# Edge stage of a graph network kernel: scatters without a limit, record buffers read in place, type counts added four tiles at a time

## What was changed

The scatter has no limit any more: the message table is longer (2^18 + 1024 rows), and each row that is not wanted gets an index of its own behind 2^18, by one more small operation on VectorE. Records have four buffers and stay in them until the last reader is done; the copies `late`, `srcs`, `here` and `kind` are gone, and VectorE writes `loc` and `typ` straight into their tables. The type counts of the four tiles of a group go into one window in PSUM, cleared by a small matmul, each at the column of its block, and VectorE adds the window in one operation instead of four. TensorE loads four more register values (the columns) for each group, VectorE loads one instead of four.

```diff
-    msgs = dram("messages_by_src_block", [E + P, MSG])
+    msgs = dram("messages_by_src_block", [int(AHEAD) + 2 * G * P, MSG])
...
-        counts = sb("counts", [P, NB * R])
+        counts = sb("counts", [P, (NB + G - 1) * R])
...
         def clear_window(e, window):
-            return e.matmul(window, onesb[0:1, :], zerob[0:1, 0:window.shape[-1]], start=True, stop=False, skip_group_check=True)
+            zeros = zerob[0:1, 0:math.prod(window.shape[1:])]
+            return e.matmul(window, onesb[0:1, :], zeros, start=True, stop=False, skip_group_check=True)
...
-            rec = [sb(f"rec{h}", [P, G, REC], c=c) for h in range(2)]
-            late = [sb(f"late{h}", [P, G, AUX], c=c) for h in range(2)]
+            rec = [sb(f"rec{b}", [P, G, REC], c=c) for b in range(DEEP)]
...
+            spare = sb("spare", [P, 2, G], c=c)
+            aside = sb("aside", [P, G], c=c)
...
-            ps_c = psum("ps_c", [P, G, R], c=c)
+            ps_c = psum("ps_c", [P, G * P], c=c)
+            sums = ps_c[:, :].rearrange("p (b r) -> p b r", r=P)[:, :, 0:R]
...
                 @block.vector
-                            e.tensor_tensor(here[h1][:, :], rec[h1][:, :, DST], blk_d[:, bass.ds(g1 * G, G)], ALU.subtract).then_inc(s_loc, 1)
+                            e.tensor_tensor(loc[:, tiles], rec[b1][:, :, DST], blk_d[:, tiles], ALU.subtract).then_inc(s_loc, 1)
...
-                                at = counts[:, bass.ds(block16[k], R)]
-                                e.tensor_tensor(at, at, ps_c[:, k, :], ALU.add).then_inc(s_cadd, 1)
+                            there = counts[:, bass.ds(block16, G * R)]
+                            e.tensor_tensor(there.rearrange("p (b r) -> p b r", r=R), there.rearrange("p (b r) -> p b r", r=R), sums, ALU.add)\
+                             .then_inc(s_cadd, 1)
...
-                        add_counts(3)
                         if last:
                             e.wait_ge(s_red, g0 + 1)
-                            e.tensor_scalar(pos[h0][:, :], posf[h0][:, :], AHEAD, None, ALU.add).then_inc(s_pos, 1)
+                            e.scalar_tensor_tensor(out=aside[:, :], in0=posf[h0][:, :], scalar=0.0, in1=spare[:, h0, :],
+                                                   op0=ALU.is_equal, op1=ALU.mult).then_inc(s_aside, 1)
+                            e.wait_ge(s_aside, g0 + 1)
+                            e.scalar_tensor_tensor(out=pos[h0][:, :], in0=posf[h0][:, :], scalar=AHEAD, in1=aside[:, :],
+                                                   op0=ALU.add, op1=ALU.add).then_inc(s_pos, 1)
...
                 @block.scalar
-                            e.activation(late[h1][:, :, :], rec[h1][:, :, WORDS:REC], ACT.Copy).then_inc(s_late, 1)
-                            e.activation(srcs[h][:, :, :], late[h][:, :, SRC - WORDS:SRC - WORDS + 1], ACT.Copy)\
-                             .then_inc(s_srcs, 1)
-                                                   scale=late[h][:, k, CUT - WORDS:CUT - WORDS + 1])
+                                                   scale=rec[b][:, k, CUT:CUT + 1])
-                            e.activation(loc[:, tiles], here[h1][:, :], ACT.Copy)
-                            e.activation(typ[:, tiles], kind[h1][:, :], ACT.Copy).then_inc(s_tab, 1)
...
                 @block.tensor
-                            wait(e, s_cadd, g * G)
+                            slot = slot_values(e, 0, g)
+                            wait(e, s_cadd, g)
+                            clear_window(e, sums)
                             for k in range(G):
-                                mm = e.matmul(ps_c[:, k, :], node[h][:, k, :], hott[h][:, k, :], start=True, stop=True)
+                                mm = e.matmul(ps_c[:, bass.ds(slot[k], R)], node[h][:, k, :], hott[h][:, k, :],
+                                              start=False, stop=True, skip_group_check=True)
                             mm.then_inc(s_c, 1)
...
                 @block.gpsimd
-                                in_=msg[h][:, k, :], in_offset=None, bounds_check=most, oob_is_err=False)\
+                                in_=msg[h][:, k, :], in_offset=None)\
                              .then_inc(s_msg[h], 16)
```

More of the change, by code:

```diff
@@ L1 @@
+import math
 from contextlib import ExitStack
@@ L57, in gnn_kernel @@
     GROUPS = T // G
+    DEEP = 4
     CH = 440 if T % 440 == 0 else T // 4
@@ L795, in gnn_kernel @@
         with messages, ExitStack() as c:
-            rec = [sb(f"rec{h}", [P, G, REC], c=c) for h in range(2)]
-            stacks = [rec[h][:, :, 0:WORDS].bitcast(BF16) for h in range(2)]
-            late = [sb(f"late{h}", [P, G, AUX], c=c) for h in range(2)]
+            rec = [sb(f"rec{b}", [P, G, REC], c=c) for b in range(DEEP)]
+            stacks = [rec[b][:, :, 0:WORDS].bitcast(BF16) for b in range(DEEP)]
             skey = [sb(f"skey{h}", [P, G], c=c) for h in range(2)]
-            here = [sb(f"here{h}", [P, G], c=c) for h in range(2)]
-            kind = [sb(f"kind{h}", [P, G], c=c) for h in range(2)]
             hot = [sb(f"hot{h}", [P, G, NB], BF16, c) for h in range(2)]
@@ L807, in gnn_kernel @@
             posf = [sb(f"posf{h}", [P, G], c=c) for h in range(2)]
-            srcs = [sb(f"srcs{h}", [P, G, 1], c=c) for h in range(2)]
             pos = [sb(f"pos{h}", [P, G], I32, c) for h in range(2)]
@@ L828, in gnn_kernel @@
             ps_n = psum("ps_n", [P, G, P], BF16, c)
-            ps_c = psum("ps_c", [P, G, R], c=c)
+            ps_c = psum("ps_c", [P, G * P], c=c)
+            sums = ps_c[:, :].rearrange("p (b r) -> p b r", r=P)[:, :, 0:R]
             s_w, s_set, s_parts = sem("weights_loaded", c), sem("constants_set", c), sem("weight_parts", c)
             s_stack = sem("weights_stacked", c)
-            s_rec = [sem(f"records_loaded{h}", c) for h in range(2)]
+            s_rec = [sem(f"records_loaded{b}", c) for b in range(DEEP)]
             s_msg = [sem(f"messages_stored{h}", c) for h in range(2)]
-            s_loc, s_typ, s_key, s_late = sem("local_dst", c), sem("types", c), sem("src_keys", c), sem("late_fields", c)
+            s_loc, s_typ, s_key = sem("local_dst", c), sem("types", c), sem("src_keys", c)
             s_hot, s_node, s_hott = sem("hot_built", c), sem("node_hot_built", c), sem("type_hot_built", c)
@@ L842, in gnn_kernel, with stored @@
             s_wp, s_m, s_tab = sem("filter2_product", c), sem("messages_ready", c), sem("tables_written", c)
-            s_src, s_srcs = sem("message_src", c), sem("src_kept", c)
+            s_src, s_spare, s_aside = sem("message_src", c), sem("spare_rows_set", c), sem("put_aside", c)
+            def stored(i, b):
+                return (2 * i + b // 2) * (16 * G)
             with nc.Block() as block:
@@ L858, in _, with group @@
                                     bparts[:, part, :].unsqueeze(1).broadcast_to([1, G, P])).then_inc(s_stack, 16)
[L860 to L865, removed]
+                    def group(g, i, b):
+                        wait(e, s_fp, g - DEEP + 1)
+                        wait(e, s_key, g - DEEP + 1)
+                        wait(e, s_typ, g - DEEP + 1)
+                        wait(e, s_tab, g - DEEP + 1)
+                        wait(e, s_hc, g - DEEP + 1)
+                        wait(e, s_src, g - DEEP + 1)
                         first = tile_values(e, 32, g * G, E)
                         for k in range(G):
-                            e.dma_start(rec[h][:, k, :], recs[bass.ds(first[k], P), :]).then_inc(s_rec[h], 16)
-                    halves(e, HALF_T, group)
+                            e.dma_start(rec[b][:, k, :], recs[bass.ds(first[k], P), :]).then_inc(s_rec[b], 16)
+                    rounds(e, GROUPS, DEEP, group)
                 @block.vector
@@ L887, in step @@
-                        if coming:
[L888 to L891, removed]
-                            e.tensor_tensor(here[h1][:, :], rec[h1][:, :, DST], blk_d[:, bass.ds(g1 * G, G)], ALU.subtract).then_inc(s_loc, 1)
-                            e.scalar_tensor_tensor(out=kind[h1][:, :], in0=rec[h1][:, :, SRC], scalar=-float(R),
-                                                   in1=rec[h1][:, :, ROW], op0=ALU.mult, op1=ALU.add).then_inc(s_typ, 1)
@@ L895, in step @@
-                        add_counts(0)
+                            g0, i0, b0 = last
+                            h0 = b0 % 2
+                            (block16,) = tile_values(e, 0, g0 * G, R * (NB - 1), 1)
+                        if coming:
+                            g1, i1, b1 = coming
+                            h1 = b1 % 2
+                            tiles = bass.ds(g1 * G, G)
+                            e.wait_ge(s_rec[b1], (16 * G) * (i1 + 1))
+                            e.tensor_tensor(loc[:, tiles], rec[b1][:, :, DST], blk_d[:, tiles], ALU.subtract).then_inc(s_loc, 1)
+                            e.scalar_tensor_tensor(out=typ[:, tiles], in0=rec[b1][:, :, SRC], scalar=-float(R),
```

(75 more changed lines are left out.)

## The computation

```python
def _L0_gnn_ref(x, f_ij, rcut_ij, idx_i, idx_j, ...):
    h = x @ W_in2f
    Wij = ssp(f_ij @ W_filt1 + b_filt1) @ W_filt2 + b_filt2      # one row per edge
    Wij = Wij * rcut_ij[:, None]
    x_ij = h[idx_j] * Wij                                        # the message
    agg = jax.ops.segment_sum(x_ij, idx_i, num_segments=n_atoms)
    return ssp(agg @ W_out1 + b_out1) @ W_out2 + b_out2

def _L1_gnn_ref(...):                                            # three layers of this
    seg = tgt * R + edge_type
    agg = segment_sum(x[src], seg, N * R).reshape(N, R, d)
    cnt = segment_sum(ones, seg, N * R).reshape(N, R, 1)         # counts by node and type
    agg = agg / clip(cnt, 1.0, None)
    out = einsum('nrd,rdo->no', agg, W_r) + x @ root_r + bias_r
```

## Where the time went without the edit

| what | value |
|---|---|
| time, median of 3 runs | 11715.76 us (11712.03 to 11723.79) |
| the profiled execution's own time | 11742.2 us |
| its span in the profile | 11740.4 us |
| GpSimd (POOL) busy over the span | 6886.3 us (59%) |
| VectorE (DVE) busy | 6808.4 us (58%) |
| TensorE (PE) matmuls busy | 7423.4 us (63%) |
| ScalarE (ACT) busy | 3928.2 us (33%) |
| first and last scatter of the edge stage start at | 1067.2 and 3377.4 us |

### Its profile

The page is one execution under the profiler, slowest core; times in us unless marked ns, Lnnn a source line. Parts: engine busy times, 40 slices in busy tenths (PEclk is TensorE's granted clock), DMA queues, the critical chain, the costliest instruction groups (busy, mean ns, idle before and its releaser), DMA issues. The chain is left out here.

```text
span 11740.4 us, 249594 instructions
## 1 busy us (share of the span) xinstructions
PE 7423.4 (63%) x41916; PEld 5387.3 (46%) x41917; DVE 6808.4 (58%) x20561; ACT 3928.2 (33%) x12334; POOL 6886.3 (59%) x7052
## 2 busy tenths in 40 slices
PE   0005989888889888777777766676666544444443
PEld 0004767776667633555555543444444333333333
DVE  7726777777779854666666653444444344444443
ACT  0155888888830033333333332222222200000000
POOL 0002777777730001777777766777777667777775
PEclk9999898999989989777777777667777755555555
DMA  0163333333347655344444354444444521111115
GB/s 15 49 195 83 75 75 75 75 76 75 75 101 188 153 195 201 97 98 97 98 97 97 97 87 99 101 101 102 100 102 101 89 53 52 52 51 52 52 52 81
DMA packets 1057683, 1090.20 MB, mean 93 GB/s; under 512 B 470848, under 2 KB 814249, under 8 KB 1044836
## 3 DMA queue, kind: packets, MB, share of 16 engines
q0 software_dynamic: 225280, 456.18, 19.4%
q1 hardware_dynamic: 705635, 575.33, 16.2%
q10 hardware_dynamic: 126720, 58.18, 2.0%
HBM read 567.09 MB, written 528.35 MB: 93 GB/s over the span
## 5 line engine op out<-in xcount | busy, mean ns | idle before, releaser
L1641 POOL DMA_INDIRECT got<-relation_products,idx x5280 | 5139.4, 973 | 3153.3 <-issue 1541.4
L1747 PE MATMUL ps_a<-hotw,got 128*128 128x128 f32 x10560 | 2390.0, 397 | 2825.8 <-DMA got<-relation_products,idx 2764.2
L1747 PEld LDWEIGHTS ps_a<-hotw,got 128*128 128x128 f32 x10560 | 2048.0, 289 | 3540.3 <-issue 1779.0
L1088 POOL DMA_INDIRECT messages_by_src_block<-msg,pos x1760 | 1743.7, 991 | 1630.6 <-ACT msg L998 1066.2
L1111 DVE TENSOR_TENSOR acc<-acc,ps_a 128x128 f32 x3520 | 1010.0, 287 | 2006.2 <-PE ps_a L1747 1594.9
L1738 PE MATMUL ps_y<-wl,hT 128*128 x1760 | 1407.3, 893 | 0.0
L1111 DVE TENSOR_TENSOR acc_odd<-acc_odd,ps_a 128x128 f32 x1760 | 505.0, 287 | 1253.5 <-PE ps_a L1747 953.2
L1655 DVE TENSOR_SCALAR hotw<-iota,loc,wgt 128x128 f32<-128x128 f32 x3520 | 1004.7, 357 | 183.3 <-issue 170.5
L1613 ACT ACTIVATE idx<-row 128x4 int32 (+1 forms) x1320 | 270.9, 205 | 2359.1 <-DMA got<-relation_products,idx 2329.3
L1602 ACT ACTIVATE yst<-ps_y 128x512 f32<-128x512 f32 x880 | 525.4, 597 | 501.3 <-issue 376.1
L1055 PE MATMUL ps_g<-hf,nodeT 128*128 x5280 | 654.8, 238 | 0.0
(11 more groups left out here) (234 smaller groups left out, 12505.7 us busy)
## 6 DMA issues: line engine op xcount, KB each, us to landing
relation_products<-yst SPq DMA_DIRECT2D x880, 256.0 KB
relation_products<-yst SPq DMA_DIRECT2D x100, 1024.0 KB, 3.9
got<-relation_products,idx POOLq DMA_INDIRECT x5280, 2.5
rec<-edges_by_dst_block SPq DMA_DIRECT2D x1760, 33.5 KB
msg<-messages_by_src_block SPq DMA_DIRECT2D x880, 64.5 KB, 2.0
msg<-messages_by_src_block ACTq DMA_DIRECT2D x880, 64.5 KB, 2.0
edges_by_dst_block<-rec SPq DMA_DIRECT2D x103, 536.0 KB, 3.5
messages_by_src_block<-msg,pos POOLq DMA_INDIRECT x1760
```

Of the source, the lines that this page charges most:

```text
L1088: e.indirect_dma_start(out=msgs, out_offset=bass.IndirectOffsetOnAxis(ap=pos[h][:, k:k + 1], axis=0), in_=msg[h][:, k, :], in_offset=None, ...
L1641: e.indirect_dma_start(out=got[h][:, k, :], out_offset=None, in_=yrows, in_offset=bass.IndirectOffsetOnAxis(ap=idx[h][:, k:k + 1], axis=0) ...
L1747: mm = e.matmul(ps_a[h][:, k, :], got[h][:, k, :], hotw[h][:, k, :], start=True, stop=True)
```

## Measured

The kernel now needs 0.77% more time.

The changed kernel takes 11816.04 us (median of 3 runs, 11809.41 to 11819.76) against 11715.76 us before: a ratio of 1.0077, 95% interval 1.0061 to 1.0093. The medians are 100 us apart, and the ratio, as recorded, makes it 0.77% or 90 us slower; the forecast was 50 us faster.

A forecast was written before the change was run, and what follows sets the result against it. The prediction took GpSimd's scatters to bound the edge stage: 49 us saved by dropping the limit, with possible waits for positions against possible relief from stretching, 50 us in all, giving 11665 us, range 11595 to 11730.

The forecast's parts named there:

- GpSimd bounds the stage: Edge stage: 1760 scatters start 1.313 us apart on GpSimd; a group of four needs 5.10 us, against 5.25 us measured.
- The limit is the 28 ns between limited scatter and free gather: GpSimd scatters: limited ones take 0.972 us, unlimited gathers 0.944; dropping the limit saves 28 ns x 1760 = 49 us.
- The counts and the records in place are off this path: Edge stage: removing ScalarE's four copies and VectorE's three count additions, and deeper record buffers, does not affect GpSimd's pace.
- A second chain, landing to messages to positions, runs nearly as long: Edge stage: chain takes 5.48 us against GpSimd's 5.40; with some 0.1 us added, part of the gain may become waiting.
- The new position form may give back the stretching: VectorE's position operation: the new form may avoid stretching, returning some of the 19 ns of mean scatter over median.
- contrary case: Edge stage: scatter stays 0.972 us, chain grows 0.15 us per two groups, TensorE as much; 35 us more, 11750 us; slower 0.12.

## Afterwards

### Why the prediction was wrong

**The main cause.** The changed kernel is 100 us slower (medians), and the stage of the scatters 104 us, mainly because the scatters of GpSimd wait for ScalarE's copy of the source index: 86.7 us in all ahead of the first scatters of groups, against 7.5 us before. With that copy moved ahead of ScalarE's four scaling copies, and nothing else altered, the waits were 1.1 us and the kernel took 11747.99 us, 1.0003 of the kernel before (11746.38 us on that chip) instead of 1.0077. The stage of the scatters was 72 us shorter. The copy stands behind ScalarE's scaling copies, which need the node features that TensorE gathers. It is late when the granted clock of TensorE falls to 1.2 GHz (0.51 from 1282 to 1288 us), because then TensorE's round, now lengthened, takes 6.05 us against 5.12 before, and four scatters need 5.05 us. A second cost of 47 us, single scatters that take longer than the median (stretching), eats the gain of 25 us from the missing limit and more.

**"GpSimd bounds the stage": right.** At its bare pace (every scatter at its median of 0.972 us, with 0.305 us of issue between them) the stage would have taken 2246 us; it took 2310 us before.

**"The limit is the 28 ns between limited scatter and free gather": the mechanism right, the size wrong.** The scatter without a limit takes 0.958 us at the median; the gather takes 0.944. The limit was worth 14 ns and the bare pace fell by 25 us, not by 49. Half of the difference was between gather and scatter, not limit and no limit. And the gain did not arrive: with the scatters without a limit as the only change the kernel took 1.0034 of the time before, since single scatters were held up longer (stretching of 84 us against 33).

**"The counts and the records in place are off this path": wrong, and this step cost the most.** It looked at what VectorE and ScalarE lose, not at what TensorE gains. The counts' new form puts four column registers and a clearing matmul into TensorE's round; from the rank product to the next transposes TensorE went from 0.25 to 1.11 us in one group of each kernel. With the products at fixed columns, clearing kept, it was 0.39 us, the waits were 27 us, and the kernel took 1.0019 of the time before. With the counts as before and the rest of the change kept it was 1.0023. So the counts decided most of the size; the sign would have been the same without them. The records in place, as the only change, gave 1.0030, by stretching. The slack that made TensorE look harmless (before, it waited 110 us for VectorE's rank products in 1700 us) is an average over two clocks: in rounds that lay mostly at 1.2 GHz it stood idle for 0.03 us, in rounds at full clock for 0.62 us. The prediction named TensorE's added work only in its contrary case, as some part of 35 us. That sum was short as well: 0.15 us for each two groups is 33 us over 440 groups, and as much again for TensorE makes 66 us.

**"A second chain, landing to messages to positions, runs nearly as long": wrong by a misreading.** This is the way from the landing of a scatter, which frees a message buffer, to the next messages, their positions and the first scatter from them. It took the scatter that ended at 2208.00 us for the last of its group and the one at 2213.48 for the first of another. Counted in fours from the start of the stage, the messages that VectorE wrote at 2212.11 us belong to the group that starts at 2216.12, and they waited for the scatter that ended at 2210.62: landing took 1.5 us, and the positions were ready some 3 us early. The releaser that the view names beside a gap of 0.30 us meant nothing, since that gap is plain issue time. The chain that was in fact nearest, gathered features to scaling copies to source copy, with 0.81 us as its shortest distance to a scatter, was not looked at.

**"The new position form may give back the stretching": wrong.** The stretching rose from 33 to 80 us. With the old form put back in the changed kernel it was 81.5 us and the time stayed at 1.0077. A scatter is stretched when it starts under VectorE's `hot` or `node` one-hot operation, and ends 0.83 us after that operation (347 scatters of the changed kernel, which hold 76.8 of its 79.7 us). Before the change `hot` mostly ended just as a scatter started; one operation more in front of it (the scatters without a limit alone: 84 us of stretching, 1.0034) or messages written 0.2 us later (the records read in place alone: 68 us, 1.0030) put it under the scatter. This part is read from the traces; no run moved the one-hot operation alone. The Trainium skill has this as a rule (SBUF — State Buffer, "Who interferes with whom"): a VectorE instruction with two SBUF inputs contends with a GpSimd instruction that reads SBUF. The traces agree for the two large one-hot operations, which both read two tiles of SBUF. They show no such contention for the new position form, which also reads two tiles, of 128x4: 2 of its 440 took over 0.2 us. The same section lists the tensor-scalar form among those that can take the port; the trace agrees, since the old form took 207 ns on average and the new one 162 ns in the same place.

**What stays open.** The counts' new form alone brings 30 us of waits and the records in place alone none (7.8 us, as before), but both together 69 us. The time at low clock within the stage was some 400 us before, 270 us with the counts alone, 353 with the records alone, 528 with both and 491 in the changed kernel; why it rises with the pair was not separated. Each of these sums is from one profile.

### What to carry to other kernels

Before an engine is called off the path, look at its rounds at the lower clock: how long they are against the pace of the engine that bounds the stage, and how long the engine stands idle in them. Here it was 5.12 against 5.11 us with 0.03 us idle, no slack at all. Put a small operation that the bounding engine waits for ahead of the long ones that wait for someone else: one moved copy was worth 0.74% of the time, and 72 us in the profile of its stage. Where a stage is bound by scatters on GpSimd, an operation added to VectorE can cost more than its own time, by where it puts the next long one.

### What the runs showed of the hardware

- Four small matmuls into PSUM columns from registers took 0.52 us in the place of 0.26 us with fixed columns, and the four transposes behind them started 0.59 us after them instead of 0.12 us (changed kernel against the one with fixed columns).
- An indirect scatter of 128 rows that starts under a VectorE one-hot of 0.56 or 0.68 us ended 0.83 us after that operation's end, 395 times within 12 ns in one trace; undisturbed it takes 0.96 us. With a limit it was 0.845 us after that end, and 0.97 us undisturbed.
- Rows that were sent to spare rows instead of dropped (6.6 MB more on the software queue, 462.73 against 456.18 MB) cost nothing that shows: the bare pace fell.
- Moving one ScalarE copy took the time at low clock in the stage from 491 to 356 us, with the same matmuls (one profile each): the granted clock differed though TensorE's work did not.
